# The first block's attention as fp32 matmuls, sums of squares by tile in place of column norms, and the opening in a new order

## The edit

In the first block the attention product takes its operands in fp32: the three products of a sequence are written to a buffer of their own and go to TensorE as they are, with the weights as loaded, so nothing is split; GpSimd makes two of the three products and VectorE the third. The up weights are squared tile by tile on ScalarE with a running sum per partition, the sums over partitions are one small matmul, and the scale comes from the largest of the 16 tiles' sums of squares; the matmuls for column norms and their reductions are gone. The load of fc1 and the first loads of up weights are issued after the first two loads of cosines, and the fc1 tiles are stored to DRAM after the last up load. The lists of the four engines are in a new order: TensorE begins with two of the four expert-by-fc2 products, fc1 is split after the first sequence's attention, and the sum over partitions for that expert product comes behind the four fc1 tiles of the first up half. The loops over the later blocks keep their instructions (their semaphore counts are shifted).

```diff
-        squares = [hid[:, b * T:(b + 1) * T].bitcast(BF16).rearrange("p (a k i) -> p a k i", a=2, k=KB)
-                   for b in range(2)]
+        squares = hid[:, 0:HALF].bitcast(BF16).rearrange("p (k i) -> p k i", k=KB)
...
+        U_first = [u_buf[:, :, :], lgb[:, 0:G * T].rearrange("p (g t) -> p g t", g=G)]
...
             sp.dma_start(fc2_raw, w_fc2.rearrange("(m p) h -> p m h", p=P)).then_inc(f2_in, 16)
-            sp.dma_start(fc1_flat, w_fc1.rearrange("p t k -> p (t k)")).then_inc(f1_in, 16)
             sp.wait_ge(const_rdy, 1)
             sp.dma_start(sim_dram[0, 0:1].rearrange("(a t) -> a t", a=1), zeros[0:1, 0:1]).then_inc(edge_out, 16)
-            for k in range(2):
-                load_up(k)
             store_sims(0)
             sp.wait_ge(simrow_out, 48)
             sp.wait_ge(edge_out, 16)
-            load_sims(0, 0)
-            sp.wait_ge(amax_rdy, 2)
-            load_sims(0, 1)
-            for k in range(2, 4):
+            for j in range(2):
+                load_sims(0, j)
+            sp.dma_start(fc1_flat, w_fc1.rearrange("p t k -> p (t k)")).then_inc(f1_in, 16)
+            sp.wait_ge(t_rdy, G)
+            sp.wait_ge(t_first, 1)
+            load_sims(0, 2)
+            load_up(0)
+            sp.wait_ge(t_rdy, 2 * G)
+            sp.wait_ge(t_first, 2)
+            load_sims(0, 3)
+            for k in range(1, 4):
                 load_up(k)
-            for t in range(LT):
-                sp.wait_ge(fc1_rdy, t + 1)
-                store_tile(t)
+            sp.wait_ge(fc1_rdy, LT)
             for k in range(4, 6):
                 load_up(k)
-            sims_used(0, 0)
-            load_sims(0, 2)
             sp.wait_ge(w2_done, LT)
             for k in range(6, 8):
                 load_up(k)
-            sims_used(0, 1)
-            load_sims(0, 3)
+            for t in range(LT):
+                store_tile(t)
 
...
             def weigh(m, j):
 
+                first = isinstance(m, int) and m == 0
                 q = BB * m + j
                 pool.wait_ge(f_rdy, q + 1)
                 pool.wait_ge(s_sem(m, j), sims_loads(m, j))
+                if first and j >= 2:
+                    pool.wait_ge(p_done, 2 * (j - 1))
+                if first:
+                    for n, k in enumerate(T_ORDER[0:2]):
+                        pool.tensor_tensor(U_first[j % 2][:, k, :], f_b[j % 2][:, k:k + T], s_of(m, j)[k],
+                                           ALU.mult).then_inc(t_rdy, n + 1)
+                    return
...
-                f_lo(0, j)
...
-            def up_squares(n):
-                act.wait_ge(upraw_in[n], 16)
-                if n >= 2:
-                    act.wait_ge(sq_used, n - 1)
-                act.activation(squares[n % 2], big[:, 2 * n * T:(2 * n + 2) * T]
-                               .rearrange("p (a k i) -> p a k i", a=2, k=KB), ACT.Square).then_inc(sq_rdy, 1)
+            def up_square(it):
+
+                act.wait_ge(upraw_in[it // 2], 16)
+                act.drain()
+                act.activation(squares, up_raw(it), ACT.Square, accum_out=nmx[:, it:it + 1])
...
             f_rows(0, 0)
             f_rows(0, 1)
+            w2_evac(0)
+            f_rows(0, 2)
+            w2_evac(1)
             act.wait_ge(scale_rdy, 1)
             act.activation(wx[:, :, 0, :], wx_raw.rearrange("p (g o) -> p g o", g=G), ACT.Copy,
                            scale=wsc[:, WX:WX + 1]).then_inc(wx_hi, 1)
             act.activation(gate[:, :, 0:NE], gate_raw, ACT.Copy, scale=wsc[:, WG:WG + 1]).then_inc(gate_hi, 1)
-            w2_evac(0)
             act.wait_ge(f1_in, 16)
             act.activation(fc1_junk, fc1_flat, ACT.Square, accum_out=amx[:, WF1:WF1 + 1])
             act.drain().then_inc(amax_rdy, 1)
-            up_squares(0)
-            w2_evac(1)
+            f_rows(0, 3)
+            std(L1, 0)
+            x1_normal(0, 0)
+            w2_evac(2)
+            first_xt_hi(0, 0)
             act.wait_ge(scale_rdy, 2)
             for t in range(LT):
                 act.activation(slot(t)[:, 0], fc1_raw[:, t], ACT.Copy, scale=wsc[:, WF1:WF1 + 1])\
                     .then_inc(fc1_hi, 1)
-            f_his(0, 0)
-            up_squares(1)
-            w2_evac(2)
-            f_his(0, 1)
-            f_rows(0, 2)
-            for j in range(BB):
-                std(L1, j)
-                x1_normal(0, j)
-                if j == 0:
-                    w2_evac(3)
-                first_xt_hi(j, 0)
-                if j in (0, 1):
-                    f_his(0, j + 2)
-                first_xt_hi(j, 1)
-                if j == 0:
-                    f_rows(0, 3)
-                for k in SQ_AT[j]:
-                    up_squares(k)
-                if j == W2_SQ_AT:
-                    for l in range(LT):
-                        w2_squares(l)
+            first_xt_hi(0, 1)
+            for it in range(0, 2):
+                up_square(it)
+            std(L1, 1)
+            x1_normal(0, 1)
+            w2_evac(3)
+            first_xt_hi(1, 0)
+            for it in range(2, 4):
+                up_square(it)
+            first_xt_hi(1, 1)
+            for l in range(LT):
+                w2_squares(l)
+            std(L1, 2)
+            x1_normal(0, 2)
+            for it in range(4, 8):
+                up_square(it)
+            std(L1, 3)
+            x1_normal(0, 3)
+            first_xt_hi(2, 0)
+            for it in range(8, 10):
+                up_square(it)
+            first_xt_hi(2, 1)
+            for it in range(10, 12):
+                up_square(it)
+            first_xt_hi(3, 0)
+            for it in range(12, 14):
+                up_square(it)
+            first_xt_hi(3, 1)
+            for it in range(14, IT):
+                up_square(it)
+            act.drain().then_inc(amax_rdy, 1)
+            act.wait_ge(p_done, 2 * BB)
             act.wait_ge(scale_rdy, 3)
             for it in range(EARLY):
                 tile_hi(it)
-            act.wait_ge(f_lo_v, 2 * BB)
-            act.wait_ge(f_lo_p, BB)
-            act.wait_ge(sq_used, IT // 2)
-            act.wait_ge(gate_w_rdy, 1)
...
+            def weigh_last(j):
+                dve.wait_ge(f_rdy, j + 1)
+                dve.wait_ge(s_sem(0, j), sims_loads(0, j))
+                if j >= 2:
+                    dve.wait_ge(p_done, 2 * (j - 1))
+                k = T_ORDER[2]
+                dve.tensor_tensor(U_first[j % 2][:, k, :], f_b[j % 2][:, k:k + T], s_of(0, j)[k],
+                                  ALU.mult).then_inc(t_first, 1)
...
-                    dve.scalar_tensor_tensor(out=xh, in0=psP[:, h, :], scalar=c_x, in1=xh, op0=ALU.mult,
+                    dve.scalar_tensor_tensor(out=xh, in0=psP[:, h, :], scalar=c_first if first else c_x, in1=xh, op0=ALU.mult,
...
-            def column_max(n):
-                dve.wait_ge(sq_used, n + 1)
-                dve.tensor_reduce(nmx[:, n:n + 1], psM[:, 0:PAIR], AX.X, ALU.max)\
-                    .then_inc(norm_used, 1)
...
+            weigh_last(0)
+            weigh_last(1)
...
+            dve.tensor_scalar(c_first, th[:, 0:1], 2.0 ** -LOG_ACT, None, ALU.mult)
+            dve.drain()
...
+            combine(0, 0)
+            weigh_last(2)
             norm_scale(WF1, 2)
             dve.drain().then_inc(scale_rdy, 1)
+            first_xt_lo(0, 0)
             fc1_los()
-            f_los(0, 0)
-            for n in SQ_FIRST:
-                column_max(n)
-            f_los(0, 1)
-            for j in range(BB):
-                combine(0, j)
-                first_xt_lo(j, 0)
-                if j in (0, 1):
-                    f_los(0, j + 2)
-                first_xt_lo(j, 1)
-                for n in SQ_AT[j]:
-                    column_max(n)
-
-            dve.drain()
-            dve.tensor_reduce(amr[:, WUP:WUP + 1], nmx[:, :], AX.X, ALU.max)
+            combine(0, 1)
+            weigh_last(3)
+            first_xt_lo(0, 1)
+            first_xt_lo(1, 0)
+            first_xt_lo(1, 1)
+            combine(0, 2)
+            combine(0, 3)
+            first_xt_lo(2, 0)
+            first_xt_lo(2, 1)
+            first_xt_lo(3, 0)
+            first_xt_lo(3, 1)
+            dve.wait_ge(amax_all, 3)
+            dve.tensor_reduce(amr[:, WUP:WUP + 1], norm_at[WUP], AX.X, ALU.max)
...
+                sums = nmx[:, :] if k == WUP else amx[:, k:k + n]
+                pe.matmul(norm_at[k], ones_f[:, :], sums, start=True, stop=True,
...
+            def xattn_first(j):
+                pe.wait_ge(t_rdy, G * (j + 1))
+                pe.wait_ge(t_first, j + 1)
+                if j == 0:
+                    pe.wait_ge(small_in, 32)
+                else:
+                    pe.wait_ge(comb, 2 * j)
+                for h in range(2):
+                    for n, k in enumerate(T_ORDER):
+                        mm = pe.matmul(psP[:, h, :], wx_raw[:, P * k:P * k + P],
```

(143 more changed lines are left out.)

## The program it belongs to

```python
emb_l = pad(ctx[:, :, :-1], left by 1); emb_r = pad(ctx[:, :, 1:], right by 1)
sim = stack([cos(ctx, emb_l), cos(ctx, ctx), cos(ctx, emb_r)], axis=1)   # cosines over the 128 rows
att = repeat(sim, 128, axis=1)
f = pad(layernorm(x), 1 on both sides)
taps = stack([f[:, :, k:k + 1024] for k in range(3)], axis=2).reshape(B, 384, 1024)
x = x + tanh(g_xattn) * einsum('bit,oi->bot', taps * att, weight)
h = layernorm(x)
s = relu(h @ up_w) ** 2 @ down_w
r = ((h @ fc1_w) @ expert_w) * sum(top2(h @ gate_w)) @ fc2_w
x = x + tanh(g_ffn) * (gamma * layernorm(s + r) + beta)
```

## The kernel as it stood

| what | value |
|---|---|
| time, median of 3 (lowest to highest) | 1102.82 us (1102.38 to 1104.8) |
| profiled execution: its own time, its span | 1099.75 us, 1098.0 us |
| TensorE busy, mean granted clock | 969.0 us (88%), 0.952 |
| VectorE, ScalarE, GpSimd busy | 532.6, 331.5, 357.3 us |
| TensorE busy in 60 to 95 us, granted clock | 22.10 of 35 us, 0.82 |
| in 95 to 123 us | 17.68 of 28 us, 0.68 |
| in 123 to 141 us | 8.05 of 18 us, 0.88 |
| in 141 to 160 us | 9.84 of 19 us, 0.68 |
| DMA in 95 to 123 us | 1 GB/s, against 332 GB/s in 0 to 23 us |

### One profiled run, no edit

How to read it: one execution, slowest core, us unless ns; L and a number is a source line. 1 busy time by engine, 2 the same in 40 slices (tenths; PEclk the granted TensorE clock), 3 DMA queues, 4 the chain that set the end, 5 groups by cost and what they waited for, 6 DMA issues and landing times.

```text
span 1098.0 us, 12555 instructions
## 1 busy us (share of the span) xinstructions
PE 969.0 (88%) x4648; PEld 450.6 (41%) x4648; DVE 532.6 (49%) x851; ACT 331.5 (30%) x429; POOL 357.3 (33%) x167
## 2 busy tenths in 40 slices
PE   0774659978859999997999999989999999999996
PEld 0332445434324444443444444434444444444442
DVE  6185338674778733551668713543677322221112
ACT  2445427554532311221332311222323112220101
POOL 3265004313577624312345623302366220000220
PEclk9987869998889999998999999999999999999998
DMA  9773127352232234423233236442332423300000
GB/s 350 236 260 130 39 87 279 129 189 81 73 115 77 77 116 163 143 90 116 77 78 115 72 110 210 139 130 62 98 85 69 116 96 109 102 20 1 20 20 38
DMA packets 61984, 123.95 MB, mean 113 GB/s; under 512 B 35042, under 2 KB 35170, under 8 KB 60642
## 3 DMA queue, kind: packets, MB, share of 16 engines
q1 hardware_dynamic: 61346, 122.60, 34.7%
q10 hardware_dynamic: 576, 0.53, 0.1%
HBM read 97.75 MB, written 19.07 MB: 106 GB/s over the span
## 4 chain that ended last, share of the span: by engine, by line
PE 69%; DVE 8%; ACT 5%; DMA 5%; POOL 4%; issue 4%; DVEq 2%; SPq 2%; ACTq 1%; POOLq 1%
PE psS L1279 27%; PE psS L1232 15%; PE psR L1232 13%; PE psR L1289 7%; PE psP L1215 5%; DMA sim_scratch<-simo 2%; DMA ring<-pair_scratch 1%; SPq L299 1%; POOL big L505 1%; ACT hid L748 1%; DVE u_buf L1025 1%; PE psM L1348 1%; POOL hid L482 1%; DVE st L835 1%; DVE s L875 1%
## 5 line engine op out<-in xcount | busy, mean ns | idle before, releaser
L1279 PE MATMUL psS<-big,hid 128*128 128x512 f16 x1536 | 334.8, 379 | 0.7 <-POOL big L505 0.7
L1279 PEld LDWEIGHTS psS<-big,hid 128*128 128x128 f16 x1536 | 150.0, 98 | 181.2 <-issue 1.2
L1232 PE MATMUL psS<-xT,ring 128*128 128x512 f16 (+1 forms) x912 | 198.8, 380 | 11.6 <-DMA ring<-pair_scratch 11.4
L1232 PE MATMUL psR<-xT,ring 128*128 128x512 f16 (+1 forms) x912 | 190.9, 369 | 0.0
L1232 PEld LDWEIGHTS psS<-xT,ring 128*128 128x128 f16 x912 | 92.0, 101 | 115.3 <-issue 21.9
L1232 PEld LDWEIGHTS psR<-xT,ring 128*128 128x128 f16 x912 | 89.8, 98 | 97.9
L492 POOL TENSOR_TENSOR y<-y,lgb 128x1024 f32<-128x1024 f32 x15 | 35.3, 2352 | 258.4 <-ACT y L647 258.4
L1289 PE MATMUL psR<-w,lgb 128*128 128x512 f16 x384 | 85.5, 379 | 0.0
L1215 PE MATMUL psP<-u_buf,wx 128*128 128x512 f16 x252 | 65.0, 419 | 20.4 <-DVE u_buf L915 17.3
L989 DVE SCALAR_TENSOR_TENSOR y<-psR,rw,y 128x1024 f32<-128x1024 f32 x15 | 19.2, 1282 | 126.6 <-PE psR L1289 126.6
L471 POOL TENSOR_TENSOR sides<-scr 128x1024 f32<-128x1024 f32 x12 | 29.5, 2462 | 149.7 <-DMA scr<-in_ctx 149.7
(11 more groups left out here) (186 smaller groups left out, 1121.0 us busy)
## 6 DMA issues: line engine op xcount, KB each, us to landing
ring<-pair_scratch SPq DMA_DIRECT2D x60, 512.0 KB, 3.8
ring<-sim_scratch SPq DMA_DIRECT2D x18, 504.0 KB
big<-in_w_up SPq DMA_DIRECT2D x8, 1024.0 KB, 9.7
out_rows<-y SPq DMA_DIRECT2D x15, 512.0 KB, 2.9
big<-in_w_down SPq DMA_DIRECT2D x14, 512.0 KB, 4.8
scr<-in_ctx SPq DMA_DIRECT2D x12, 576.0 KB, 4.0
pair_scratch<-ring SPq DMA_DIRECT2D x12, 512.0 KB, 3.8
sim_side<-sim_scratch SPq DMA_DIRECT2D x11, 504.0 KB
```

What stands on the lines that cost most here:

```text
L1232: mm = pe.matmul(up_bank[t % NR][:, cols], rows[:, a, k, :], xT[:, k, b, cols], start=(k == 0 and a == 0 and b == 0), stop=(k == KB - 1 an ...
L1279: mm = pe.matmul(psS[:, HALF * h:HALF * h + HALF], hT[:, i, a, P * j:P * j + P], dn[:, i, b, HALF * h:HALF * h + HALF], start=(i == 0 and ...
```

## Forecast, written ahead of the run

The prediction took the opening, before the first up half, as bound by a chain of waits, not any engine's rate. Its terms, 11 + 13 + 4 + 5 - 3 = 30 us, gave 1073 us, between 1058 and 1088.

## Measured

The kernel now needs 3.9% less time.

The kernel after takes 1061.67 us (median; 1060.95 to 1063.42) against 1103.81 us for the kernel before (1102.38 to 1109.0): a ratio of 0.9612, 95% interval 0.9578 to 0.9647, so 42 us less where 30 were forecast. The profiled execution took 1060.95 us with a span of 1059.2 us, 38.8 us less than the one before, and a mean granted clock of 0.965.

A forecast was written before the change was run, and what follows sets the result against it.

The forecast's parts named there:

- First term: Opening, store of the cosines: issued ahead of fc1 and up loads, lands about 11 us sooner; first product near 35 us.
- Second term: First product to first sequence's normalised rows: 24 us instead of 37.5 without splits and column norms, a gain of 13.
- the 8 us for fp32 and 9.5 for fp16: First block's attention on TensorE: six fp32 matmuls take 8 us, 18 fp16 ones took 9.5, so little is saved.
- I expect only 4 and 5 us there: Gains from first to fourth sequence's normalised rows (4 us) and on to the up half (5 us).
- The 3 us of loss at the expert product's sum: Start of up half: VectorE waits for this sum behind four fc1 tiles before freeing the first bank, about 3 us lost.
- The strongest way to the other side: Opening: new lists interlock, each sequence takes 30 us instead of 18.6, ending near 1111 us; chance of slower 0.04.

## Afterwards

### Why the prediction was right in its direction and too small

**The main cause is the order of the lists.** With all three parts of the change (fp32 attention, sums of squares by tile, loads behind the first cosines) but every engine's list in the old order, the kernel took 1097.6 us, 0.9933 of before; with the new order it takes 1061.7 us, 0.9612. So about 35 of the 42 us are the order, given the parts. Singly, in the old order, the loads made it 0.7% slower, the sums 0.9% faster, and the fp32 attention changed nothing (1.0008, interval 0.999 to 1.0026). What the order does is seen at the first attention: with the old lists and all parts GpSimd's products for it were done at 41.5 us and it started at 71.2. VectorE's list held the third product behind fc1's split until 69.9, and TensorE's list held the attention behind the sum for fc1's scale, which waited for fc1's load and squares until 53.8, and behind two expert products until 69.8. With the new lists it starts at 42.2.

**That the opening is bound by a chain of waits and not by an engine's rate: right.** Over the whole execution TensorE is busy for 961.1 us after, against 969.0, VectorE for 518.8 against 532.6, ScalarE for 323.4 against 331.5 and GpSimd for 337.5 against 357.3; ScalarE's squares even grew, from 15.0 to 16.9 us plus 3.0 us of reading sums. No engine lost as much as half of the 42 us. The waits shrank.

**First term, 11 us from the cosines' earlier store: measured 9.0 at the first product.** The mechanism held: the store took 3.80 us, no longer 13.63. But the price belongs to the new lists: with the loads moved alone the first product also started 8.7 us sooner, and the kernel lost 8 us, because fc1's later landing held up TensorE's list (the sum for fc1's scale came at 54.1 us, not 44.1). With the new lists and the loads put back it lost 7.8 us by the medians, 6 by the ratios to before.

**Second term, 13 us to the first normalised rows: measured 16.5.** These rows were right within 2 us (59 forecast, 57.8 measured), the reason only in part. Removing splits and column norms was named; what counted was that the attention and its combining came ahead of the expert products, fc1's split and the column norms. From the first product to these rows passed 37.5 us before, 31.6 with the fp32 attention alone (no splits), 43.1 with all parts in the old lists and 21.1 after. That the fp32 matmuls save little on TensorE was right, but the 8 us for fp32 and 9.5 for fp16 that it set side by side add up the mean times of records that overlap: an attention took 5.3 to 7.4 us in fp32 and 4.1 to 6.9 in fp16, so fp32 saves nothing there.

**The step that failed: "I expect only 4 and 5 us there", from the first to the fourth sequence's normalised rows and on to the up half.** Measured 13.6 and 9.3, so 22.9 where 9 were forecast. The prediction took each sequence's chain of statistics and turns (the transposes on TensorE) as irreducible and did not look at what stood between its links. With the three parts in the old lists the two stretches still took 52.7 and 20.8 us, against 55.9 and 20.7 before and 42.2 and 11.4 after; so the parts alone gave 3 us and nothing, and the order gave the rest.

Where in the lists it lies is read from the traces. Before, the third sequence's attention was done at 103.7 us, and VectorE combined it at 114.7, behind two column maxima in its list; the second and fourth waited 10 and 12 us behind the same kind of work. After, the second and third wait 0.8 and 1.7 us, and still the first two steps from one sequence's rows to the next hardly shrank (17.3 and 19.1 us before, 17.0 and 17.7 after), because their attention now starts 2.2 and 2.6 us behind the rows of the sequence before and no longer 2.5 and 3.8 us ahead of them. The gain lies behind the third sequence's rows: from there to the up half passed 40 us before, 37 with all parts in the old lists, 19 after. Two pairs of fc1 tiles, 5.2 and 6.2 us, left the chain. And the up half no longer waits for the up weights' scale, the first splits and the expert product's sum: from the last copy of turned rows to its begin passed 10 us before, 9 with all parts in the old lists, 0.1 after. No run moved these one at a time. One guess fell: putting the fourth sequence's combining back behind the third's turn lengthened the last step from 7.5 to 15.2 us, but moved the up half by only 1.9 us: the last turns still waited on ScalarE, which makes two squares between each two of their copies.

That it is the place and not the work is supported by the column norms: put back behind the turns, in the new lists, they cost 2.8 us by the medians and 1.5 by the ratios, within the noise, where taking them out of the old lists gained 9 to 10 us.

**The 3 us of loss at the expert product's sum: right at the first up tile, no term at the end.** That tile lost 3.0 us, 2.5 of them this wait. With the sum made early that wait went, a later one grew from 4.35 to 7.30 us, and the kernel took 1062.9 us, no less than 1061.7. What the prediction didn't see is the other side of the same move: with the sum out of its way the up half itself began 10 us sooner against the turned rows.

**What the sum lacked: 6.7 us given back in the up half.** The first up tile came 45.5 us sooner, the down half 38.8 us. In the trace after, TensorE waits 4.35 us for VectorE before the eighth up tile, and runs that tile in 8.26 us where before it took 5.34 (mean granted clock 0.63 in 167.5 to 175.7 us, after that wait; before 1.00 in 203.0 to 213.7 us, without one); these two are 7.3 us. ScalarE waits 7.7 us for down weights, which the queue issues behind the first staged up tiles, and so takes the first up tile's result 10.6 us after that tile began, where before it was 5.4; those loads come only 36.4 us sooner, because the up weights' scale is ready only after the up half has begun. This is read from the traces; no run took those loads out of their place.

**That the time fell into the forecast range is in part luck.** The two largest misses have opposite signs: 13.9 us too few from the first rows to the up half, 6.7 us of loss that no term had. By this sum the time without that loss would have been near 1055 us, below the range of 1058 to 1088.

The strongest way to the other side, that the new lists interlock and each sequence takes 30 us, did not happen: the three steps from one sequence's rows to the next took 17.0, 17.7 and 7.5 us.

### What to carry to other kernels

Where an opening is a chain of short steps over several engines, write beside each link when its data were ready and when its instruction started; the gap is what the engine's list put ahead of it, and that is the most that a new order can win there, however little the work shrinks. Closing a gap pays only where no other link takes its place: here two gaps shrank by 9 us each and the steps around them shrank by 0.4 and 1.3 us, while the last step and the way from it to the up half gave 21 us. Price a bundle of changes by the chain that is left and not by the work it removes: a transfer that lands 9 us sooner was worth minus 8 us in one order of the lists and plus 6 to 8 in another. And look at what follows the stretch that gets faster: loads that hang on an event inside it come sooner only by that event's own gain.

### What the runs showed of the hardware

Tiny VectorE operations stretched until GpSimd's operation beside them ended. In the kernel after, two operations on 128x2 elements took 1.72 and 2.23 us, where their like took 0.15 to 0.17 us, on the chain to the first sequence's normalised rows (timelines of VectorE and of GpSimd; the second ends at 50.07, GpSimd's pair of products at 50.04):

```profile
46.04 1.72 DVE L1000 TENSOR_SCALAR amr<-amr 128x2 f32<-128x2 f32 x1
47.84 2.23 DVE L1002 TENSOR_SCALAR wexp<-amr 128x2 int32<-128x2 int32 x1
50.14 0.17 DVE L1004 TENSOR_SCALAR wsc<-wexp 128x2 int32<-128x2 int32 x1
```

```profile
44.69 5.35 POOL L485 TENSOR_TENSOR lgb<-hid 128x1024 f32<-128x1024 f32 x2 [2.55 <-DMA hid<-sim_scratch]
```

The same two lines took 0.17 us each with the parts in the old lists, where no GpSimd product ran beside them. The Trainium skill, "SBUF — State Buffer", section "Who interferes with whom", says that VectorE and GpSimd share a pair of ports that one instruction holds for its whole length, and that a `tensor_scalar` can need it; by that rule the second to start waits for the other's end, and the trace agrees, with ends 0.03 us apart.

An fp32 attention of twelve records took 5.32 to 7.44 us after, and the eighteen fp16 matmuls that it replaces 4.05 to 6.85 us before (the shortest of both at a granted clock of 1.00, the full 2.4 GHz): fp32 was no shorter on TensorE, it only spared the splits.
